# Second attention split into two halves of the keys, the first half computed beside feed-forward steps

**Trace summary.** How to read it: one execution, slowest core, us unless ns; L and a number is a source line. 1 busy time by engine, 2 the same in 40 slices (tenths; PEclk the granted TensorE clock), 3 DMA queues, 4 the chain that set the end, 5 groups by cost and what they waited for, 6 DMA issues and landing times. The chain is left out here.

```text
span 1125.1 us, 17284 instructions; the slowest of 8 cores (1119.5 to 1125.1 us)
## 1 busy us (share of the span) xinstructions
PE 959.6 (85%) x5806; PEld 416.6 (37%) x5806; DVE 843.1 (75%) x1483; ACT 668.1 (59%) x1138; POOL 564.9 (50%) x639
## 2 busy tenths in 40 slices
PE   5979898999899998998999998979785488888846
PEld 2434333333333343333333443434332145555522
DVE  4796678888888888888785457774488679899746
ACT  5856466666666666666667654545442177677813
POOL 4988433433443344343334566655443166567833
PEclk9999999999999999999999999989887699999967
DMA  8500100000010000000000000000000000000000
GB/s 217 142 1 1 29 1 2 17 13 1 1 29 1 1 9 20 1 2 1 1 1 1 1 1 1 1 1 1 1 0 1 1 1 1 1 1 2 2 0 10
DMA packets 20007, 14.58 MB, mean 13 GB/s; under 512 B 5040, under 2 KB 17232, under 8 KB 19920
## 3 DMA queue, kind: packets, MB, share of 16 engines
q1 hardware_dynamic: 19920, 13.48, 4.7%
HBM read 10.06 MB, written 0.26 MB: 9 GB/s over the span
## 5 line engine op out<-in xcount | busy, mean ns | idle before, releaser
L746 POOL TENSOR_TENSOR HL<-H,HH 128x512 f16<-128x512 f32 x256 | 300.9, 1178 | 367.5 <-ACT HH L716 365.1
L1599 DVE TENSOR_REDUCE MX<-PS 128x2 f32<-128x1024 f32 x128 | 155.9, 1218 | 13.2 <-PE PS L1581 13.2
L716 ACT CAST HH<-H 128x512 f16<-128x512 f32 x256 | 156.7, 612 | 14.7 <-DVE H L812 14.5
L1592 ACT ACTIVATE P<-PS 128x1024 f32<-128x1024 f32 x128 | 131.2, 1025 | 40.3 <-PE PS L1575 39.5
L709 ACT ACTIVATE SG<-PS 128x512 f32<-128x512 f32 x150 | 89.5, 597 | 109.1 <-PE PS L355 108.5
L804 DVE SCALAR_TENSOR_TENSOR SG<-SG,PS 128x512 f32<-128x512 f32 x150 | 102.8, 686 | 65.5 <-ACT SG L709 64.0
L1415 POOL TENSOR_TENSOR PL<-P,PH 128x512 f16<-128x512 f32 x96 | 116.9, 1236 | 58.4 <-ACT PH L1393 54.9
L812 DVE SCALAR_TENSOR_TENSOR H<-SG,PS 128x512 f32<-128x512 f32 x106 | 72.5, 684 | 91.7 <-PE PS L355 65.9
L706 ACT ACTIVATE SG<-PS 128x512 f32<-128x512 f32 x106 | 63.1, 595 | 85.5 <-PE PS L355 85.0
L816 DVE TENSOR_TENSOR H<-SG,PS 128x512 f32<-128x512 f32 x150 | 103.0, 687 | 5.2
L353 PE MATMUL PS<-XTH,WG 128*128 128x512 f16 x256 | 98.2, 384 | 9.0 <-issue 3.9
(11 more groups left out here) (252 smaller groups left out, 1929.7 us busy)
## 6 DMA issues: line engine op xcount, KB each, us to landing
WST<-in_L_ffn_Wg SPq DMA_DIRECT2D x8, 256.0 KB, 6.1
WST<-in_L_ffn_Wu SPq DMA_DIRECT2D x8, 256.0 KB, 5.9
WST<-in_L_ffn_Wd SPq DMA_DIRECT2D x8, 256.0 KB, 7.9
KR<-KQ SPq DMA_DIRECT2D x48, 32.0 KB, 1.9
QA<-KQ SPq DMA_DIRECT2D x48, 32.0 KB, 1.9
X<-in_L_attn_x SPq DMA_DIRECT2D x4, 256.0 KB, 7.7
RMD<-in_L_ffn_down_proj SPq DMA_DIRECT2D x1, 512.0 KB, 9.7
RWQ<-in_L_attn_Wq SPq DMA_DIRECT2D x1, 256.0 KB, 4.6
```

The source lines that it names most:

```text
L716: nc.scalar.copy(HH[:, m % 4, :], H32[:, m % 4, :]).then_inc(s["hi"], 1)
L746: nc.gpsimd.tensor_tensor(HL[:, m % 4, :], H32[:, m % 4, :], HH[:, m % 4, :], ALU.subtract).then_inc(s["h"], 1)
L1592: nc.scalar.activation(P0[:, k % PRING, :, :], PS[:, S0_BANK:S0_BANK + 2, :], ACT.Exp, scale=float(D0) ** -0.5).then_inc(s["p32"], 1)
L1599: nc.vector.reduce_max(MX0[:, u % 2, i, 2 * pair:2 * pair + 2], PS[:, M0_BANK:M0_BANK + 2, :], AX.X)\
```

**Old kernel.**

- time, median of 3: 1127.64 us (1127.43 to 1127.76)
- the profiled execution, time and span of its slowest core: 1126.87, 1125.1 us
- busy share PE, DVE, ACT, POOL: 85%, 75%, 59%, 50%
- last feed-forward matmuls: about 799 us
- GpSimd subtractions 700:720 us, feed-forward (HL) and experts (MHL): 5 and 4
- GpSimd subtractions of the experts (MHL), 800:870 us: 18
- eight route operations of the last experts (GpSimd, L911), chain of waits: 3.21 us
- XTL that starts the last experts, end of the span: 1086.85, 1125.1 us

**Computes.**

```python
x = x + 0.5 * ffn0(layernorm(x))          # 8 experts, 128 -> 512 -> 128, silu gate, all summed
x = x + attn0(layernorm(x))               # 16 heads of 8, within a strided group of 512
x = x + 0.5 * ffn0(layernorm(x))
x = x + 0.5 * moe(layernorm(x))           # top 2 of 16 experts, 128 -> 64 -> 128, clipped gate
x = x + attn1(layernorm(x))               # 8 heads of 64, one shared k and v
x = x + 0.5 * moe(layernorm(x))

def attn1(x):                             # x: (b, 2048, 128)
    xn = layer_norm(x) * norm_w + norm_b  # so x is normed twice in a row
    q, (k, v) = heads(xn @ Wq), split(xn @ Wkv)
    attn = softmax(q @ k.T * 64 ** -0.5)
    return layer_norm(concat(attn @ v) @ Wo) * out_norm_w + out_norm_b
```

**Change tried.** The second attention goes over the keys in two halves of 1024 with a rescaled sum, 64 steps each; a step is now 256 queries against two tiles of 128 keys. Order of the work: the rounds of the first two groups of experts two to a feed-forward step, then their closings with the queries of all 8 heads and 32 maxima; then the first half, three attention steps to a feed-forward step; then the rounds of the last two groups, with 32 maxima beside their closings; then the second half. The other 32 maxima of a half run beside its first steps. ScalarE and GpSimd take seven of eight steps, VectorE the eighth. GpSimd rescales and adds the halves. The feed-forward steps beside the first half take tanh in place of silu, one more VectorE operation. The two norms ahead of the second attention become one (`(var(1+eps)+eps^2)^-0.5`), applied by ScalarE; two operations of the route move from GpSimd to VectorE.

```diff
+        MOE_ALONE = 2 * PAIRS
+        LEAD = 14
+        A1_STEPS, A1_LAST = 64, 83
+        def round_of(r):
+
+            near = [("max", 0, 4 * (r - Q_AT - 1) + i) for i in range(4)] if 0 < r - Q_AT <= H1 else []
+            return [("moe", r, 0), ("moe", r, 1)] + near + ([("query", r - Q_AT, 0)] if 0 <= r - Q_AT < H1 else [])
+
+        Q_AT = PAIRS + 10
+        while rounds[0] <= Q_AT:
+            give(n, 1, *[x for r in rounds[:2] for x in round_of(r)])
+            n, rounds = n + 1, rounds[2:]
+        for r in rounds:
+            give(n, 1, *round_of(r))
+            n += 1
+        step, back = -LEAD, list(range(2 * PAIRS, NG * PAIRS + 11))
+        while step < A1_STEPS + 5:
+            give(n, 0, ("att", 0, step), ("att", 0, step + 1))
+            give(n, 1, ("att", 0, step + 2))
...
+        for r in back:
+            for half in range(2):
+                give(n, 1, ("back", r, half))
...
+                near = 4 * (r - NG * PAIRS - 2) + 2 * half
+                if 0 <= near < H1 * TG:
+                    give(n, 1, ("max", 1, near), ("max", 1, near + 1))
...
         def by_silu(n):
 
-            return n <= FIRST_EXP or n > LAST_EXP
+            return n <= FIRST_EXP or LAST_EXP < n < FIRST_EXP1
...
-            for r in range(2):
-                for i in range(TG):
-                    last = nc.gpsimd.tensor_scalar(SA[:, r, i, :], IOTA[:, :], IF[:, i, r:r + 1],
-                                                   W12[:, r, i:i + 1], ALU.is_equal, ALU.mult)
+            for r in range(2):
+                nc.gpsimd.tensor_tensor(SB[:, r, :, :], SA[:, r, :, :], W12[:, r, :].rearrange("p (t o) -> p t o", o=1)
+                                        .broadcast_to([P, TG, E1]), ALU.mult).then_inc(s["sc"], 1)
...
-        CM = dict(evac=5, turn=6, add=6, stats=6, apply=7, apply2=8, tr=9, hi=9, lo=9, k=10, v=11)
+        CM = dict(evac=5, turn=6, add=6, stats=6, apply=7, tr=8, hi=8, lo=8, k=9, v=10)
...
+        A1 = dict(nm=-6, m_pe=-4, m_ev=-2, al=-1, sc=2, ot=14, add=15, mul=16)
+        def max_order(ph):
+
+            return [(h, ck, i) for ck in (2 * ph, 2 * ph + 1) for h in range(HEADS) for i in range(TG)]
+
+        def far_max(k):
+
+            p, odd = divmod(k + LEAD, 2)
+            return HEADS * TG + p if 0 <= p < HEADS * TG and not odd else None
+        def on_act(k):
+            return k % 8 != 7
...
+                for kk in range(2):
+                    kt = ph * 8 + 2 * j + kk
+                    out = PS[:, score_bank(ph, k), kk * 256:kk * 256 + 256]
+                    nc.tensor.matmul(out, KA[:, kt * P:(kt + 1) * P], Q1[:, h, qs], start=True, stop=False)
+                    last = nc.tensor.matmul(out, KB[:, kt * P:(kt + 1) * P], QB[:, h, qs], start=False, stop=True)
+                last.then_inc(s["st"], 1)
...
+            h = head_at(k, "sc")
+            if ph and h is not None:
+                acc = OACC[:, :, h * D1:(h + 1) * D1]
+                pool.wait_ge(s["al"], h + 1)
+                pool.wait_ge(s["post"], 2 * HEADS)
+                g_.tensor_tensor(acc, acc, AL[:, h, :].rearrange("p (t o) -> p t o", o=1).broadcast_to([P, TG, D1]),
+                                 ALU.mult).then_inc(s["sc"], 1)
+                g_.tensor_tensor(LACC[:, h, :], LACC[:, h, :], AL[:, h, :], ALU.mult).then_inc(s["sc"], 1)
+            h = head_at(k, "ot")
+            if h is not None:
+                os = out_tiles(h)
+                pool.wait_ge(s["oev"], 2 * HEADS * ph + 2 * h + 2)
+                if ph:
...
+                    g_.tensor_tensor(OT[:, h % 2, :, :], os[:, :, 0:D1], os[:, :, D1:2 * D1], ALU.add)\
+                        .then_inc(s["sc"], 1)
+                else:
+                    g_.tensor_tensor(OACC[:, :, h * D1:(h + 1) * D1], os[:, :, 0:D1], os[:, :, D1:2 * D1], ALU.add)\
+                        .then_inc(s["post"], 1)
```

More of the change, by code:

```diff
@@ L220, in program @@
         ld_c = sem("ld_c")
-        c = sems("const", "zero idn iota whi wlo ehi elo elod pad pool one derived vzero vone kq s16")
+        c = sems("const", "zero idn whi wlo ehi elo elod pad pool one derived vzero kq s16")
         out_done = sem("out_done")
@@ L451, in constants_pool @@
                 for half in range(2):
-                    g_.memset(V0[:, half, :, :, D0:D0 + 1], 1.0).then_inc(c["vone"], 1)
+                    g_.memset(V0[:, half, :, :, D0:D0 + 1], 1.0).then_inc(c["vzero"], 1)
             if n == 8:
@@ L509, in program @@
         MOE_N = closing_at[NG - 1] + A0["lo"] + 1
[L510 to L522, removed]
@@ L523, in program, with give @@
-        N_STEPS = max(moe_at) + 1
-        MOE_ALONE = min(r for n in moe_at for r, half in moe_at[n] if n > FFN_N + CF["evac"] and half == 0)
+        MOE_ALONE = 2 * PAIRS
+        LEAD = 14
+        A1_STEPS, A1_LAST = 64, 83
+        order_at, n, rounds = {}, MOE_N, list(range(-3, 2 * PAIRS + 11))
+        def give(n, part, *items):
+            order_at.setdefault(n, ([], []))[part].extend(items)
+        def round_of(r):
+            near = [("max", 0, 4 * (r - Q_AT - 1) + i) for i in range(4)] if 0 < r - Q_AT <= H1 else []
+            return [("moe", r, 0), ("moe", r, 1)] + near + ([("query", r - Q_AT, 0)] if 0 <= r - Q_AT < H1 else [])
@@ new lines, in program @@
+        Q_AT = PAIRS + 10
[9 more added lines that the diff above has]
+            give(n, 1, ("att", 0, step + 2))
+            if step == 13:
+                give(n, 1, ("back", 2 * PAIRS - 3, 0), ("back", 2 * PAIRS - 3, 1))
+            step += 3
+            n += 1
@@ new lines, in program @@
+        n = max(n, FFN_N + CF["evac"] + 1)
+        for r in back:
+            for half in range(2):
+                give(n, 1, ("back", r, half))
+                if step <= A1_STEPS + 6:
+                    give(n, 1, ("att", 0, step))
+                    step += 1
+                near = 4 * (r - NG * PAIRS - 2) + 2 * half
+                if 0 <= near < H1 * TG:
+                    give(n, 1, ("max", 1, near), ("max", 1, near + 1))
+            n += 1
+        step = -LEAD
+        N_STEPS, A1_FROM = max(n, FFN_N + CF["lo"] + 1), step
@@ L527, in ffn_at, with work @@
+        FIRST_EXP1 = min(n for n in order_at if any(x[0] == "att" and x[2] >= 0 for x in order_at[n][0]))
+        def work(n, part):
+            return order_at.get(n, ((), ()))[part]
         def ffn_at(n):
@@ L547, in ffn_closing @@
             b, k = divmod(n, FSTEPS)
-            return b - 1 if b and k == CF[what] else None
+            return b - 1 if 0 < b <= 2 * NG and k == CF[what] else None
         def ffn_next(b):
@@ L641, in layer0_pe @@
                     att0_values_pe(pe, sa, *values_at[n])
+                for kind, x, y in work(n, 0):
+                    att1_pe(pe, att_s[1], x, y)
                 m = n - FFN_LAG
@@ L731, in layer0_act @@
                     norm_scale(a, 2, g)
[L732 to L735, removed]
+                for kind, x, y in (*work(n, 0), *work(n, 1)):
+                    if (kind, x, y) == ("back", 2 * PAIRS + HI_LAG, 0):
+                        a.wait_ge(att_s[1]["post"], 2 * HEADS)
+                    if kind in MOE_SPAN:
+                        moe_act(a, moe_s, x, y, MOE_SPAN[kind], kv_s)
+                    elif kind == "query":
+                        query_act(a, att_s[1], x)
+                    elif kind == "att":
+                        att1_act(a, att_s[1], x, y)
         def layer0_pool(pool, s, sa):
@@ L768, in layer0_pool @@
                         expert_lo(pool, nc.gpsimd, e, a)
-                if n in moe_at:
-                    for r, half in moe_at[n]:
-                        moe_pool(pool, moe_s, r, half, FIRST)
+                for kind, x, y in (*work(n, 0), *work(n, 1)):
+                    if kind in MOE_SPAN:
+                        moe_pool(pool, moe_s, x, y, MOE_SPAN[kind])
+                    elif kind == "att":
+                        att1_pool(pool, att_s[1], x, y)
                 if n == MOE_N + 2:
@@ L840, in layer0_dve @@
                     norm_stats(v, 2, g)
[L841 to L853, removed]
+                if n == MOE_N:
+                    normed(v, 2, NG - 1)
+                if n == MOE_N + 6:
+                    nc.vector.memset(KB[64:96, :], 0.0).then_inc(c["one"], 1)
+                if n == MOE_N + 9:
+                    v.wait_ge(c["one"], 3)
+                    nc.vector.memset(KB[64:65, :], MSC).then_inc(c["one"], 1)
+                for kind, x, y in (*work(n, 0), *work(n, 1)):
+                    if kind == "max":
+                        maximum_dve(v, att_s[1], x, y)
+                    elif kind in MOE_SPAN:
+                        moe_dve(v, moe_s, x, y, MOE_SPAN[kind], kv_s)
+                    elif kind == "query":
+                        query_dve(v, att_s[1], x)
+                    else:
+                        att1_dve(v, att_s[1], x, y)
         HI_LAG = 4
@@ L1076, in moe_act @@
                 route_keep(a, s, gi, 0)
```

(243 more changed lines are left out.)

478 lines of the change are left out of this document (147 added, 331 removed).

**Effect.** Run time went up by 1.4%.

The changed kernel takes 1144.2 us against 1127.7 us: a ratio of 1.0143, 95% interval 1.0126 to 1.0160, so 16 us slower. In some executions the cores of one die or both have a lower granted clock and the kernel takes longer; ratios are of the others (here 1143.2 to 1145.0 us), and where too few were left, no interval is given. The profiled execution took 1143.44 us, with a span of 1141.6 us on its slowest core.

A forecast was written before the change was run, and what follows sets the result against it. TensorE was taken to fill the feed-forward steps, and ScalarE and GpSimd the attention steps. Stages from 655 us summed to 1081 against 1075 before; with the end 2 us shorter, a span of about 1129, time 1130 us, range 1104 to 1156.

The forecast's parts named there:

- The side: Whole kernel: faster or slower than before; chances faster 0.42, within 0.2% 0.10, slower 0.48, with 1130 us forecast.
- the sum: Stage times added from 655 us: 903 after the first half, 981 before the second, 1081 at the end, against 1075 before.
- Hiding brings little: Last 25 feed-forward steps: TensorE already fills them, so putting 64 attention steps there, three at a time, hides little.
- The first half: 64 attention steps beside feed-forward steps: 120 us less 4, at 5.6 us per feed-forward step with three attention steps.
- The start of the second half: After the first half: 16 remaining rounds, closings and 32 maxima take 78 us, to 981, then a lead of 9.
- The second half at 1.32 us a step: Last 64 attention steps, alone: the old attention's rate of 1.32 us each, 85 us, ending at 1075.
- The faster side, 1106 us: Engines pack as in bare attention: 5.2 us a combined step, 1.25 alone, cheap double rounds; these give 9, 5, 10 us.
- The double rounds: Two expert rounds a feed-forward step, before the first half: on the faster side no more than TensorE's 6.2 us, giving 10.
- Load and clock as rivals: Second half, rivals posed for the experiments: ScalarE and GpSimd load (seven of eight steps), or lower granted clock; no chances given.

**Why the prediction had the right side, partly by luck, and was short on the size.**

**The measured cause.** The change is 16 us slower because in the second half VectorE must merge each head with the first half's sum, and the program puts that merge ahead of the split of every eighth step (the two operations by which VectorE makes the high and the low part of a probability tile) and of the next head's row of maxima. VectorE waits for GpSimd's part of the merge (15.2 us in six waits), ScalarE then waits for the split (15.8 us in six waits) and TensorE for the row (10.0 us in four). TensorE idles, and its granted clock falls from 1.00 to a mean of 0.73 to 0.83. With the merge, and the turn and projection that read it, moved four steps later, and nothing taken away, the kernel took 1126.5 us in place of 1144.2 us, 0.12% under the kernel before.

**The side: right, and partly luck.** Slower had a chance of 0.48 against 0.42 for faster, and the forecast of 1130 us was 0.2% above the kernel before. What made the changed kernel clearly slower is a wait that the sum did not have; with that wait out of the way the kernel was level, and 0.12% on the other side.

**Hiding brings little: right.** The prediction said that the last feed-forward steps already fill TensorE, so that half an attention put beside them gains little. Beside them TensorE was busy 93% (825 to 875 us), and with the first half run behind the feed-forward steps in place of beside them the kernel took 1151.2 us: hiding is worth 7 us.

**The first half: faster than forecast.** Its 64 steps were to take 116 us (787 to 903 us) and took 102 (791 to 893 us): a feed-forward step with three attention steps took 5.2 us where 5.6 had been taken. That is 14 us to the good, the rate that the forecast had kept for its other side.

**The start of the second half: near, by luck.** The second half's first exp was forecast at 990 us and came at 985. That is the 14 us gained in the first half, against 4 us lost before it and 5 us lost in the rounds and closings themselves (92 us from 893 to 985 us, forecast 87).

**The second half at 1.32 us a step: wrong, and the step that missed the size.** The rate was that of the old attention. 64 steps were to take 85 us and took 99.9 us. As a price of the work it was fair: the first half's steps, which have no merge, took 85 us when run behind the feed-forward steps, and with the merge moved later the second half took 80 to 83 us. Busy times were forecast at about 1.22 us a step on ScalarE and on GpSimd; with the merge moved later they were 1.05 and 1.22 us (67.4 and 78.1 us over 64 steps). What the sum left out was a new wait between queues. It has no term for the merge at all, and did not ask in which order VectorE meets it. This 15 us, with 4 us before the first half, 5 us between the halves and 2 to 3 us more after the last exp, less the 14 us gained in the first half, make the 12.6 us between the forecast span of 1129 us and the measured 1141.6 us. The two large errors nearly cancel: with the first half at its forecast rate the span would have been about 1156 us, an estimate from these numbers, and the time just beyond the range of 1104 to 1156 us. The kernel with the later merge is within 4 us of the forecast of 1130 us; there too the terms err on both sides.

**The faster side, 1106 us: one of its three parts came.** It supposed that the engines pack as tightly as in the bare attention. A feed-forward step with three attention steps at 5.2 us came, as said. An attention step alone at 1.25 us did not in the changed kernel (1.56 us), and nearly did with the merge moved later (80 to 83 us for 64 steps). The double rounds did not give the 10 us put on them: the first half began at 791 us, 4 us later than forecast. These 10 us do not follow from their own terms either: 11 steps of 6.2 us in place of 72 us in all save 4 us, which would make that side about 1112 us. Even with the merge put right the new order is level with the old one. A cost that was found is that of the 64 maxima beside the closings: with 8 columns in place of 512 read in each, and the merge where the change put it, the kernel took 1130.6 us, some 14 us less. How the rest of the gains and costs, the single norm, the tanh steps and the double rounds, share the balance was not separated.

**Load and clock as rivals.** With the merge moved later ScalarE and GpSimd have the same load and the loss is gone; so the load was not it. Giving VectorE a quarter of the second half's splits, in place of an eighth, left 1144.6 us, and on top of the later merge it took the kernel from 1126.5 to 1139.7 us (one profiled execution). The clock falls after the waits: in one turn TensorE did nothing for 2 us at a clock of 0.98, and was at 0.50 right after. Ten extra matmuls, once in eight steps, raised the clock in the second half to between 0.83 and 1.00, and the kernel still took 1145.4 us in its profiled execution; but they held TensorE up by 9 to 13 us themselves, an estimate from their times. So the lower clock is a consequence of the waits that adds to their cost, and how much of the loss goes through it stays open.

**What to carry to other kernels.**

When work is moved or split, list for each engine the order in which its queue meets the new operations, and ask of each what stands behind it: an operation that waits must not stand ahead of one that another engine needs within its buffer depth (here four steps). Busy times bound a stage only from below; where no engine is near full, as in this second half (77% at most), look for such a wait; moving one operation a few steps is a cheap test. Putting work beside steps that already fill an engine gained little here: 7 us for a half whose 64 steps take 85 us alone. And a total that comes out near is no proof of its terms: compare each stage with its forecast.

**What the runs showed of the hardware.**

The two operations of VectorE's split take up to two and three times as long when GpSimd works beside them. In the old attention, on all eight cores, the 88 casts to the high part (128x512, float32 to float16) that met GpSimd for less than a tenth of their time took 0.41 to 0.43 us each; all 256 took 0.77 us on average, the longest 1.39. Of the subtractions behind them 68 hardly met GpSimd and took 0.68 us on average, and 71 met it throughout and took 1.5 us. The profiled core had averages of 766 and 1014 ns in the old attention and of 1161 and 1327 ns in the new second half, where GpSimd has seven steps of eight. The share of steps alone does not set them: with the 64 maxima ahead of the halves narrowed and the second half's steps unchanged, the averages over all cores were 1.01 and 1.06 us, where the changed kernel had 1.10 and 1.24 us; it goes by how the two engines' operations happen to fall. Two casts of one core:

```profile
1015.34 0.42 DVE L1509 CAST PH<-P 128x512 f16<-128x512 f32 x1
...
1027.24 1.26 DVE L1509 CAST PH<-P 128x512 f16<-128x512 f32 x1
```

Both are of the kernel with the merge moved later; at 1015.4 us GpSimd was just changing from its 0.73 us sum of a head to its next subtraction, at 1027.2 us a subtraction had been running for 0.2 us. The Trainium skill, "SBUF — State Buffer", section "SBUF: two separate sides", has a reason: VectorE and GpSimd share one pair of ports under an exclusive lock, which a VectorE operation needs in a two-port mode or with two inputs from SBUF (the latter against a GpSimd operation that reads SBUF). By that rule the trace agrees: both operations of the split are of those kinds, and the maximum, which reads PSUM, took 0.68 to 0.69 us on average in every kernel.
